# PV quads at alternating distances of three and five pairs in an attention pipeline

### Which function is being tuned?

```python
# for each of 6 nodes c, with in_q, in_k, in_v earlier nodes
q = ew[c, 0] * (nodes[in_q] @ We[eq] + be[eq])
k = ew[c, 1] * (nodes[in_k] @ We[ek] + be[ek])
v = ew[c, 2] * (nodes[in_v] @ We[ev] + be[ev])
o = _mha(q, k, v, Wq[c], Wk[c], Wv[c], Wo[c])    # softmax(q k^T / sqrt(16)) v, then Wo
nodes[c] = act_w[c] * o + q
# later, the rotary layer
q, k = _rope(q, k)
attn = softmax(einsum('bhqd,bhkd->bhqk', q, k) * HEAD_DIM ** -0.5)
y = einsum('bhqk,bhkd->bhqd', attn, v)           # then @ wo_w + wo_b
```

### What was edited?

The loop over a group goes pair by pair in place of steps of two pairs. PV quads stand behind pairs 7, 10, 15, 18, 23 and so on of a group, so three and five pairs apart in turn; the last quad of a group stands behind pair 2 of the next. Jobs move to places in the gaps of five or beside a PV, given in pairs. The first-edge projection q1 for the node blocks is made two blocks ahead, in the second group of a block. The last step of the fold on VectorE comes after the next maximum, as before, but is now written at the head of the next pair.

```diff
-ROWS_STEP, FOLD_STEP = 24, 10
+PV_FIRST, PV_GAPS = 7, (3, 5)
+ACC_AT = 4
+FOLD_AT, ROWS_AT, TURN_AT, OUT_AT = 20, 47, 36, 45
+FIRST_Q1_AT, Q1_AT, Q2_AT = 5, 53, 13
+WT_AT, WC_AT = 53, 61
+K_AT, SECOND_K_AT, V_AT = 13, 29, 45
+LATE_V_AT = 48
+ROT_Q1_AT, ROT_Q2_AT = 13, 29
+SPLIT_LATER = {"nas": 4, "rot": 8}
+def pv_places():
+    places, at = {}, PV_FIRST
+    for quad in range(16):
+        places[at % GROUP] = quad - 16 * (at // GROUP)
+        at += PV_GAPS[quad % len(PV_GAPS)]
+    return places
...
-            self.jobs[0, 14] = ("turn",) + self.block_before
-            self.jobs[0, 18] = ("out",) + self.block_before
+            self.jobs[0, TURN_AT] = ("turn",) + self.block_before
+            self.jobs[0, OUT_AT] = ("out",) + self.block_before
...
-            self.jobs[0, 2] = ("q1",) + self.block_after
-            self.jobs[0, 6] = ("q2",) + self.block_after
+            self.jobs[0, Q2_AT] = ("q2",) + self.block_after
+        if (c, b) == (0, 0):
+            self.jobs[0, FIRST_Q1_AT] = ("q1",) + self.block_after
+        after_next = divmod(c * NBLK + b + 2, NBLK)
+        if after_next[0] < NODES:
+            self.jobs[1, Q1_AT] = ("q1",) + after_next
...
-                        if s == 2 and g not in (0, ROT_GROUP):
-                            acc_copy(g - 1)
+                    if p == ACC_AT and g not in (0, ROT_GROUP):
+                        acc_copy(g - 1)
...
-                    if s % 2 == 0 and (s > 2 or g not in (0, ROT_GROUP)):
-                        pv_quad(kind, n // 4 - 2)
-                    score_tile(kind, n + 1)
-                    if ahead < end_of(g):
-                        max_tile(ahead + 1)
+                    if p in PV_AT and (PV_AT[p] >= 0 or g not in (0, ROT_GROUP)):
+                        pv_quad(kind, 16 * g + PV_AT[p])
```

More of the change, by code:

```diff
@@ L41 @@
 GROUP = 16 * HEADS
-STEPS = GROUP // 2
 LEAD = GROUP + 24
-ROWS_STEP, FOLD_STEP = 24, 10
 KEPT = 12
-SPLIT_LATER = {"nas": 2, "rot": 4}
 STACKS = 3
@@ L117, in maximum_of @@
     return head, r % 4, 1 - r // 4 % 2, r // 8
+PV_FIRST, PV_GAPS = 7, (3, 5)
[13 more added lines that the diff above has]
+    return places
+PV_AT = pv_places()
 class Body:
@@ L132, in __init__ @@
             if first + i not in (0, ROT_GROUP):
-                self.jobs[i, FOLD_STEP] = ("fold", node, b)
+                self.jobs[i, FOLD_AT] = ("fold", node, b)
             if not (self.last_of_kind and i == self.groups - 1):
-                self.jobs[i, ROWS_STEP] = ("rows", node, b)
+                self.jobs[i, ROWS_AT] = ("rows", node, b)
         if kind == "nas":
@@ L145, in nas_jobs @@
         if self.block_before[0] >= 0:
-            self.jobs[0, 14] = ("turn",) + self.block_before
-            self.jobs[0, 18] = ("out",) + self.block_before
+            self.jobs[0, TURN_AT] = ("turn",) + self.block_before
+            self.jobs[0, OUT_AT] = ("out",) + self.block_before
         if self.block_after[0] < NODES:
-            self.jobs[0, 2] = ("q1",) + self.block_after
-            self.jobs[0, 6] = ("q2",) + self.block_after
+            self.jobs[0, Q2_AT] = ("q2",) + self.block_after
[4 more added lines that the diff above has]
+            self.jobs[1, Q1_AT] = ("q1",) + after_next
         if b == 0 and c + 1 < NODES:
-            self.jobs[0, 22] = ("wt", c + 1, 0)
-            self.jobs[0, 30] = ("wc", c + 1, 0)
+            self.jobs[0, WT_AT] = ("wt", c + 1, 0)
+            self.jobs[0, WC_AT] = ("wc", c + 1, 0)
         if (c, b) == (1, 0):
-            self.jobs[0, 26] = ("v", 1, NBLK - 1)
+            self.jobs[0, LATE_V_AT] = ("v", 1, NBLK - 1)
         if c + 1 < NODES and b < NBLK - 1:
-            self.jobs[1, 4] = ("k", c + 1, b + (b > 0))
+            self.jobs[1, K_AT] = ("k", c + 1, b + (b > 0))
         if c + 1 < NODES and b == 0:
-            self.jobs[1, 14] = ("k", c + 1, 1)
+            self.jobs[1, SECOND_K_AT] = ("k", c + 1, 1)
         if c == 0 and b or 1 <= c < NODES - 1:
-            self.jobs[1, 18] = ("v", c + 1, b - (c == 0))
+            self.jobs[1, V_AT] = ("v", c + 1, b - (c == 0))
     def rot_jobs(self):
         if self.b:
-            self.jobs[0, 14] = ("turn", 0, self.b - 1)
-            self.jobs[0, 18] = ("out", 0, self.b - 1)
+            self.jobs[0, TURN_AT] = ("turn", 0, self.b - 1)
+            self.jobs[0, OUT_AT] = ("out", 0, self.b - 1)
         if self.b + 1 < NBLK:
-            self.jobs[1, 4] = ("q1", 0, self.b + 1)
-            self.jobs[1, 14] = ("q2", 0, self.b + 1)
+            self.jobs[1, ROT_Q1_AT] = ("q1", 0, self.b + 1)
+            self.jobs[1, ROT_Q2_AT] = ("q2", 0, self.b + 1)
 class Serial:
@@ L251, in count_jobs @@
             for i in range(x.groups):
[L252 to L259, removed]
+                for p in range(GROUP):
+                    n = GROUP * (x.first + i) + p
+                    ring.append(("score", n))
+                    if n + LEAD < end_of(x.first):
+                        ring.append(("max", n + LEAD))
+                    if (i, p) in x.jobs:
+                        job(x, (i, p))
     return number, ring
@@ L636, in _ @@
                     next_queries(g + 3)
-                for s in range(STEPS):
-                    name, node, of = x.jobs.get((i, s), (None, None, None))
+                for p in range(GROUP):
+                    name, node, of = x.jobs.get((i, p), (None, None, None))
                     if name == "k":
-                        next_keys(node, of, SPLIT[JOB[x, (i, s)]])
-                if (i, ROWS_STEP) in x.jobs:
+                        next_keys(node, of, SPLIT[JOB[x, (i, p)]])
+                if (i, ROWS_AT) in x.jobs:
                     send_max_rows(g + 1)
@@ L754, in _ @@
             for i in range(x.groups):
-                for s in range(STEPS):
-                    name = x.jobs.get((i, s), (None,))[0]
+                for p in range(GROUP):
+                    name = x.jobs.get((i, p), (None,))[0]
                     if name not in ("q2", "k"):
                         continue
-                    job = JOB[x, (i, s)]
+                    job = JOB[x, (i, p)]
                     if x.kind == "rot":
@@ new lines, in _ @@
+                for p in range(GROUP):
+                    n = GROUP * g + p
+                    act.wait_ge(S["st_ready"], n + 1)
+                    if n % 4 == 0:
+                        need(act, S["pv_done"], (n - KEPT) // 4 + 1)
+                    act.activation(probs[:, n % KEPT, :], turn_bank(TURN_OF["score", n]), ACT.Exp,
+                                   scale=float(dims[kind]) ** -0.5).then_inc(S["exp_done"], 1)
+                    name, node, b = x.jobs.get((i, p), (None, None, None))
+                    if name:
+                        job = JOB[x, (i, p)]
+                    if x.jobs.get((i, p - SPLIT_LATER[kind]), (None,))[0] in ("q2", "k"):
+                        high_part(JOB[x, (i, p - SPLIT_LATER[kind])], t_tmp[:, :] if kind == "nas" else rot_sum)
+                    if p == ACC_AT and g not in (0, ROT_GROUP):
+                        acc_copy(g - 1)
+                    if name == "rows":
+                        rows_copy(job, g + 1)
+                    if name == "turn":
+                        turn_copy(job, node if kind == "nas" else None)
+                    if kind == "nas" and name == "q1":
+                        first_edge(node, b, job)
+                    if kind == "nas" and name == "q2":
+                        whole_part(job)
+                    if name == "k":
+                        whole_part(job, joined[:, node % 2, 0, D:D + 1])
+                    if name == "wt":
+                        act.wait_ge(S["job_full"], job + 1)
+                        act.activation(edges_turned[:, :], job_bank(job)[:, 0:2 * D], ACT.Copy) \
+                            .then_inc(S["job_read_act"], 1)
+                    if name == "wc":
+                        act.wait_ge(S["job_full"], job + 1)
+                        joined_copy(node, job_bank(job)).then_inc(S["job_read_act"], 1)
+                    if name == "v":
+                        cell_values(node, b, job)
@@ L1285, in _ @@
                     continue
-                pv_quad(kind, 16 * x.first - 2)
-                pv_quad(kind, 16 * x.first - 1)
+                for p in range(GROUP):
+                    if PV_AT.get(p, 0) < 0:
+                        pv_quad(kind, 16 * x.first + PV_AT[p])
                 fold(x.first - 1, JOB[x, 0])
@@ L1302, in _ @@
                 g = x.first + i
-                for s in range(STEPS):
-                    n = GROUP * g + 2 * s
+                for p in range(GROUP):
+                    n = GROUP * g + p
                     ahead = n + LEAD
-                    if s == 0:
+                    if p == 0:
                         pe.wait_ge(S["max_rows_in"], 16 * 2 * (g + 1))
@@ L1313, in _ @@
                             pe.wait_ge(S["nas_k_in"], KEYS_IN[kind] * (2 + NBLK * (x.node + 1)))
```

(23 more changed lines are left out.)

### What does the profiler show before the change?

One profiled execution on the slowest core, in us unless ns is written; L12 is line 12 of the kernel. 1 busy time (PEld: TensorE's weight loads), 2 busy tenths in 40 slices (PEclk: granted clock), 3 DMA queues, 4 the chain that ended last, 5 costly groups with the idle time before them and its releaser, 6 DMA issues.

```text
span 3474.4 us, 51495 instructions
## 1 busy us (share of the span) xinstructions
PE 3237.5 (93%) x19084; PEld 1318.2 (38%) x19084; DVE 2796.0 (80%) x5007; ACT 2375.7 (68%) x4576; POOL 203.6 (6%) x445
## 2 busy tenths in 40 slices
PE   7977999999999999999999999999937999999996
PEld 3443333333333333333333333333313333333334
DVE  4247888888888888888898888999567799999944
ACT  2321877777777777777777777777821587777781
POOL 3410000000000000000000000000000000000000
PEclk7565999999999999999999999999975699999997
DMA  0013222122111222121213221111022000010000
GB/s 21 1 24 68 58 43 45 27 53 52 40 33 32 49 43 44 32 56 35 39 32 58 43 44 28 29 28 28 4 75 62 14 16 22 16 22 16 16 3 13
DMA packets 91089, 118.29 MB, mean 34 GB/s; under 512 B 16563, under 2 KB 50867, under 8 KB 90198
## 3 DMA queue, kind: packets, MB, share of 16 engines
q1 hardware_dynamic: 90838, 114.99, 16.7%
HBM read 82.96 MB, written 31.99 MB: 33 GB/s over the span
## 4 chain that ended last, share of the span: by engine, by line
PE 85%; DVE 7%; ACT 4%; DMA 1%; issue 1%; SPq 1%; POOL 0%; DVEq 0%; ACTq 0%
PE ps L1202 30%; PE ps L1218 28%; PE ps L1186 14%; DVE row_max L1578 3%; PE ps L1152 3%; ACT big L942 2%; PE ps L1050 2%; PE ps L1127 1%; ACT ob L878 1%; PE ps L1038 1%; SPq L462 1%; PE ps L1070 1%; DMA parts_k<-big 1%; PE ps L1157 1%; DVE stats L1423 1%
## 5 line engine op out<-in xcount | busy, mean ns | idle before, releaser
L1578 DVE TENSOR_REDUCE row_max<-ps 128x1 f32<-128x512 f32 x4096 | 2547.1, 684 | 364.3 <-PE ps L1186 311.2
L942 ACT ACTIVATE big<-ps 128x512 f32<-128x512 f32 x4096 | 2116.8, 607 | 596.5 <-PE ps L1202 592.4
L1186 PE MATMUL ps<-kst,qst 51*128 51x512 f32 (+1 forms) x4096 | 1539.2, 463 | 63.2 <-DMA kst<-parts_k 59.9
L1202 PE MATMUL ps<-qst,kst 51*128 51x512 f32 (+1 forms) x4096 | 1260.9, 427 | 50.3 <-DVE ob L1604 39.0
L1218 PE MATMUL ps<-big,vst 128*17 128x512 f32 x8192 | 1097.8, 606 | 3.6 <-ACT big L942 1.8
L1202 PEld LDWEIGHTS ps<-qst,kst 51*128 51x128 f32 (+1 forms) x4096 | 680.6, 187 | 1072.0 <-DVE row_max L1578 629.0
L1186 PEld LDWEIGHTS ps<-kst,qst 51*128 51x128 f32 (+1 forms) x4096 | 704.4, 191 | 481.0 <-ACT big L942 367.0
L1218 PEld LDWEIGHTS ps<-big,vst 128*17 128x17 f32 x8192 | 140.8, 95 | 285.3 <-ACT big L942 177.6
L1519 DVE TENSOR_REDUCE big<-ps 128x4 f32<-128x512 f32 x64 | 41.2, 686 | 117.7 <-PE ps L1039 117.7
L824 ACT ACTIVATE ob<-ps 12x512 f32<-12x512 f32 x64 | 36.6, 571 | 137.3 <-PE ps L1173 137.3
L1050 PE MATMUL ps<-ob,big 32*128 32x512 f32 x128 | 119.1, 1079 | 0.4 <-ACT big L800 0.4
(11 more groups left out here) (185 smaller groups left out, 1178.1 us busy)
## 6 DMA issues: line engine op xcount, KB each, us to landing
qst<-parts_q SPq DMA_DIRECT2D x288, 128.0 KB
kst<-parts_k SPq DMA_DIRECT2D x176, 128.0 KB, 4.8
parts_q<-parts SPq DMA_DIRECT2D x28, 512.0 KB, 2.8
parts_k<-parts SPq DMA_DIRECT2D x20, 512.0 KB, 2.8
qst<-parts_q SPq DMA_DIRECT2D x128, 64.0 KB
parts_k<-big SPq DMA_DIRECT2D x8, 512.0 KB, 7.6
qst<-nothing SPq DMA_DIRECT2D x128, 24.0 KB
qst<-rows_sent SPq DMA_DIRECT2D x128, 24.0 KB
```

What stands on the lines that cost most here:

```text
L942: act.activation(probs[:, n % KEPT, :], turn_bank(TURN_OF["score", n]), ACT.Exp, scale=float(dims[kind]) ** -0.5).then_inc(S["exp_done"], 1)
L1186: pe.matmul(turn_bank(TURN_OF["max", j]), qst[rows_at, q0:q0 + P], kst[rows_at, k0:k0 + BLK], start=True, stop=True).then_inc(S["tile_read ...
L1202: pe.matmul(turn_bank(TURN_OF["score", n]), kst[rows_at, k0:k0 + P], qst[rows_at, q0:q0 + BLK], start=True, stop=True).then_inc(S["st_read ...
L1578: dve.tensor_reduce(row_max[:, g % 2, to:to + 1], turn_bank(TURN_OF["max", j]), AX.X, ALU.max) \
```

### How long did it take before?

| | before |
|---|---|
| median of 3 runs | 3477.97 us |
| profiled execution, its own time | 3476.21 us |
| its span in the profile | 3474.4 us |
| TensorE matmul busy | 3237.5 us (93%) |
| VectorE busy | 2796.0 us (80%) |
| ScalarE busy | 2375.7 us (68%) |
| TensorE on the chain that ended last | 85% |
| mean granted TensorE clock | 0.926 |

### What happened to the run time?

Run time went down by 6.2%.

| | before | after |
|---|---|---|
| median | 3477.27 us (4 runs) | 3268.30 us (4 runs, 3244.22 to 3290.26) |
| ratio, 95% interval | | 0.938 [0.928, 0.948] |
| profiled execution, its span | 3476.21 us, 3474.4 us | 3244.22 us, 3242.4 us |
| TensorE matmul busy | 3237.5 us (93%) | 3050.2 us (94%) |
| VectorE busy | 2796.0 us (80%) | 2783.1 us (86%) |

A forecast was written before the change was run, and what follows sets the result against it. VectorE was to become the bound: 40.7 us of maxima, 1.1 us of other work and 2 us of exposed jobs make 43.8 us a group against 47.2; 3.4 us x 64 groups saves 218 us, giving 3260 us, range 3190 to 3385.

The forecast's parts named there:

- An undisturbed turn, from one PV to the next with no job between, waits for its own exponential: Old order: the last maximum before each PV waits 0.42 us for the exponential of the first score after the last PV.
- A job in the middle of five fills that wait: Gaps of five: a job there fills the 0.42 us wait; an estimated 2 us of job time a group stays exposed.
- The longer lead hides 1.10 us of the accumulator's copy in each group: Before a group's first PV: last PV now two pairs ahead of the copy, which should hide its 0.60 + 0.50 us.
- A group took 47.2 us: Long stage before the change: 64 pairs take 2200 / 2984 x 64 = 47.2 us, against 41.3 us for undisturbed turns.
- VectorE needs 5.09 us for eight maxima and becomes the bound, at 43.8 us a group: Group after: 40.7 us of maxima, 1.1 us fold, output and final maximum, 2 us exposed jobs make 43.8 us.
- forecast 3.4 us a group: Saving in each of 64 groups, 218 us in all, which gives 3260 us.
- The way to the other side, a second PV that waits for an exponential, 256 us: Three-pair gaps: second PV waits one 0.50 us exponential in 512 turns, giving 3516 us; chance of slower 0.06.
- q1 two blocks ahead: First-edge projection made earlier: the prediction names no saving for it and has no term for it in its sum.

### Why was the prediction right, with two terms that cancelled?

The time was forecast at 3260 us and measured at 3268 us, 6.2% less than before (ratio 0.938, interval 0.928 to 0.948). The main cause is the one named: TensorE could not keep VectorE fed, and with gaps of three and five pairs it nearly can. VectorE's idle time in front of its row maxima fell from 141.8 to 36.8 us in the stretch from 800 to 2000 us, 5.5 to 1.3 us a group, while the busy time of one maximum stayed at 0.62 us; a group of the node layer went from 46.0 to 41.9 us. Of these 4.1 us, 8 x 0.20 = 1.6 us are pairs with no job between them (eight took 5.16 us before and 4.96 us after); the other 2.5 us are jobs and copies that TensorE's feeding no longer stops for.

Both halves are needed, and the runs show it. With the quads back behind every fourth pair and all else of the change kept the kernel took 3442 us (0.992 of before). With quads at three and five, but the jobs directly ahead of a PV, 3372 us (0.970). With even gaps of four and the jobs in their middle, 3408 us (0.985). The two alone give 3.0% and 1.5%, together 6.2%.

Point by point:

- *An undisturbed turn, from one PV to the next with no job between, waits for its own exponential.* Right. Seven banks in a ring make the fourth maximum behind a PV wait for the reader of the first score behind it. In gaps of four that happened behind nearly every PV: 158.3 us of waiting in 1200 us, and eight pairs took 5.16 us, with VectorE dry between them. After the change it is 58.4 us, and eight pairs take 4.96 us.
- *A job in the middle of five fills that wait.* Right. A fold costs 0.24 us there (5.20 against 4.96 us for its eight pairs) and 0.70 us directly ahead of a PV (5.66 us). In gaps of four and ahead of a PV it cost 1.05 us, 0.59 us of its own and 0.47 us in which the next score waited for its bank. With only the fold back ahead of a PV the kernel took 3289 us; the change took 3268 us, and a form of it with shifted quads, on the same chip as the 3289 us, 3262 us.
- *The longer lead hides 1.10 us of the accumulator's copy in each group.* Wrong. The copy and an exponential stood on the chain with 0.60 and 0.50 us, and their length was taken for their cost. The turn that held them was 2.69 us long and its neighbour 2.59 us, so the cost was 0.10 us; ScalarE would have been idle for 0.52 us there without the copy. Only where the q1 projection stood ahead of the same PV, in 22 of the 64 groups, was the turn 0.76 us longer than an undisturbed one. A kernel with the quads shifted so that the lead is three pairs in place of five took 3262 us, no slower than the change. The 1.10 us was no term of the sum for the time after, so the forecast did not suffer.
- *A group took 47.2 us.* Too long: the stretch from 400 to 2600 us holds more than the loop. From final maximum to final maximum it was 46.0 us in the node layer and 44.9 us in the rotary layer (43.4 us at the full clock).
- *VectorE needs 5.09 us for eight maxima and becomes the bound, at 43.8 us a group.* Wrong in the reason, and too long. While tiles wait for it, VectorE's maxima follow each other at 0.60 us (nine in 5.46 us, the last at its full 0.68 us): as estimates 4.80 us for eight and 38.4 us for 64. The run of eight in 5.09 us held waits too short for the timeline to part. After the change VectorE still waits for TensorE behind most PVs: in 389 of 459 cases its first maximum there starts within 0.1 us of the end of its tile's matmul. So TensorE sets the pace, 4.96 us for eight pairs or 39.7 us a group; jobs, copies and other waits add 2.2 us: 41.9 us. The forecast of 43.8 us was 1.9 us too long, that of 47.2 us 1.2 us, and the two nearly cancel in the difference (forecast 3.4 us a group; measured 4.1 us in the node layer and, at the full clock, 2.7 us in the rotary layer). That the time came out within 8 us is in part luck.
- *The way to the other side, a second PV that waits for an exponential, 256 us.* It didn't come: PV's waits for exponentials fell from 72.6 to 18.4 us in 1200 us.
- *q1 two blocks ahead.* The sum gave it nothing, and so it was: one block ahead again, 3261 us.

TensorE was 93% busy before and is 94% busy now, so its busy share told nothing of the room that the order of its work left. The Trainium skill says so, Perfetto Trace Analysis, section Identifying the Most-Contended Engine: "matmul busy %" is not a good measure of how near TensorE is to its limit, while for VectorE occupancy is. By that rule, the trace agrees: VectorE's busy share went from 80 to 86%, with the same work in 7% less span.

What stays open: whether eight such pairs can be run in less than 4.96 us. By its pace VectorE could follow to some 4.80 us (an estimate); TensorE's own waits in them, where they were read, were 0.27 and 0.16 us for exponentials of the long gap. No run changed that.

### What carries over to other kernels?

A step on the chain has a length, not a cost: measure the period with it and the period without it, and subtract, at more than one place: the same copy cost 0.10 us in most groups, and 0.76 us together with a projection beside it. Where one engine feeds readers through a small ring of banks, uneven gaps between the pieces that stop the feeding can be better than even ones, as here: only the long gap meets the ring's own wait, and a job set into the middle of it runs in part in the time of that wait (a fold of 0.59 us cost 0.24 us). Both the gap and the place in it matter.

### What was not expected of the hardware?

- VectorE's row maximum of 128 x 512 from PSUM is listed at 681 ns each, but while tiles wait they follow each other at 0.60 us, so the listed duration overlaps with the next. A run that looks unbroken can therefore hide waits: 23 maxima in one run take 14.28 us, where that pace gives 22 x 0.60 + 0.68 = 13.9 us. So it was with the run of eight before, 5.09 us against 4.88 us. The timeline of VectorE after, 2700 to 2725 us:

```profile
2699.75 14.28 DVE L1596 TENSOR_REDUCE row_max<-ps 128x1 f32<-128x512 f32 x23
```

- The staged queries come late at some groups after the change: TensorE's weight loads waited for that DMA 14 times, 14.5 us in 1200 us, where no such wait is listed before. The faster pace alone is not the reason: with the jobs directly ahead of a PV, at 3372 us, it was also 14 times, 15.4 us. These waits may be part of what keeps a group above 39.7 us; no run tested it.
